# Final LayerNorm of a routed FFN: norm groups of 1, 1, 2, 4, 4 and 4 tiles, one Newton chain for the last four, two shifts directly behind an addition

## The edit

The groups from tile 4 on become (4, 8), (8, 12) and (12, 16) in place of (4, 6), (6, 8), (8, 11), (11, 14) and (14, 16). GpSimd computes five powers in place of six, VectorE one Newton chain in place of two. The shifts of groups 3 and 4 stand directly behind the additions of steps 21 and 27, ahead of the statistics there, and the applications of tiles 8 to 11 stand behind step 27, those of 12 to 15 behind step 28.

```diff
-GROUPS = [(0, 1), (1, 2), (2, 4), (4, 6), (6, 8), (8, 11), (11, 14), (14, 16)]
-POWERS = 6
-POWER_BEFORE = {0: 1, 1: 2, 3: 3, 4: 4, 6: 5}
-SHIFT_AFTER = {15: 1, 17: 2, 20: 3, 22: 4, 25: 5}
-APPLY_AFTER = {16: [1], 18: [2], 19: [3], 21: [4], 22: [5], 23: [6], 24: [7], 25: [8], 26: [9], 27: [10],
-               28: [11, 12, 13, 14, 15]}
+GROUPS = [(0, 1), (1, 2), (2, 4), (4, 8), (8, 12), (12, 16)]
+POWERS = 5
+POWER_BEFORE = {0: 1, 1: 2, 3: 3, 7: 4}
+SHIFT_AFTER = {15: 1, 17: 2}
+SHIFT_BEHIND_ADD = {21: 3, 27: 4}
+APPLY_AFTER = {16: [1], 18: [2], 19: [3], 21: [4], 22: [5], 23: [6], 24: [7],
+               27: [8, 9, 10, 11], 28: [12, 13, 14, 15]}
...
                 add(j)
+                if j in SHIFT_BEHIND_ADD:
+                    shift_3(SHIFT_BEHIND_ADD[j])
                 t = done_after(j)
```

## What the kernel has to compute

```python
x = _layernorm(x + attn(x, gamma, beta, Wqkv, Wout))      # linear attention, elu + 1
logits = x @ router_w                                     # 14 experts, each token takes one
sel = (gelu(x @ w1[e] + b1[e]) @ w2[e] + b2[e])           # e = argmax(logits), F = 256
x = x + sel * softmax(logits)[e]
x = (x - mean(x)) / sqrt(var(x) + 1e-5)                   # the second _layernorm
```

## Where the time went without the edit

| what | us |
|---|---|
| median of three runs | 110.03 (109.9 to 110.36) |
| the profiled execution's own time | 108.85 |
| its span in the profile | 107.1 |
| busy: PE, PEld, DVE, ACT, POOL | 79.6, 68.1, 64.1, 59.5, 64.3 |
| chain that ended last, whole span: PE, ACT, issue, DVE | 59%, 15%, 11%, 9% |

### Its profile

The page is one execution under the profiler, slowest core; times in us unless marked ns, Lnnn a source line. Parts: engine busy times, 40 slices in busy tenths (PEclk is TensorE's granted clock), DMA queues, the critical chain, the costliest instruction groups (busy, mean ns, idle before and its releaser), DMA issues.

```text
span 107.1 us, 2197 instructions
## 1 busy us (share of the span) xinstructions
PE 79.6 (74%) x590; PEld 68.1 (64%) x590; DVE 64.1 (60%) x270; ACT 59.5 (56%) x186; POOL 64.3 (60%) x109
## 2 busy tenths in 40 slices
PE   5988999999996983619699685878989979650000
PEld 3775979989885962416499475777879959440000
DVE  4699986746498898931002633346588585877600
ACT  0435994775498999930422525375367668454210
POOL 6778999900023969267677373730185888777770
PEclk9999999999999999965559999999999999997555
DMA  2939999400000005507543261633166101011110
GB/s 83 324 94 307 365 306 292 113 4 0 0 6 3 0 0 197 197 30 249 178 142 102 87 182 37 181 101 110 56 211 205 57 26 49 25 49 52 49 49 24
DMA packets 9818, 12.16 MB, mean 114 GB/s; under 512 B 1442, under 2 KB 7502, under 8 KB 9806
## 3 DMA queue, kind: packets, MB, share of 16 engines
q1 hardware_dynamic: 8276, 9.55, 27.2%
q0 software_dynamic: 1024, 2.11, 7.3%
q10 hardware_dynamic: 506, 0.36, 1.1%
HBM read 6.07 MB, written 2.11 MB: 76 GB/s over the span
## 4 chain that ended last, share of the span: by engine, by line
PE 59%; ACT 15%; issue 11%; DVE 9%; POOL 1%; POOLq 1%; DVEq 0%
PE ps_o L1055 18%; PE ps_k L1055 16%; PE ps_q L1055 10%; PE ps_a L1055 6%; ACT hid L720 4%; PE ps_r L1055 4%; ACT k_parts L725 3%; ACT rows L641 3%; ACT rows L653 2%; DVE acc L1005 2%; PE ps_t L1065 1%; POOLq L80 1%; DVE pre L861 1%; PE ps_t L1055 1%; PE ps_t L1171 1%
## 5 line engine op out<-in xcount | busy, mean ns | idle before, releaser
L1055 PE MATMUL ps_o<-w_sb,hid 128*128 x116 | 19.4, 291 | 6.3 <-ACT hid L720 3.9
L525 POOL DMA_INDIRECT acc<-x_rows,source x16 | 16.3, 1016 | 11.6 <-issue 4.6
L1005 DVE SCALAR_TENSOR_TENSOR acc<-ps_o,share,acc 128x128 f32 x29 | 10.2, 352 | 20.4 <-PE ps_o L1055 14.9
L1055 PEld LDWEIGHTS ps_o<-w_sb,hid 128*128 128x128 f32 x116 | 15.6, 196 | 8.3 <-issue 8.3
L544 POOL DMA_INDIRECT out<-k_parts,source x16 | 16.0, 997 | 4.6 <-issue 4.0
L397 POOL TENSOR_TENSOR rstd<-ve,exponent 128x4 f32<-128x4 f32 (+3 forms) x14 | 12.5, 895 | 8.2 <-DVE ve L1043 6.7
L720 ACT ACTIVATE hid<-ps_k,shared 128x128 f32<-128x128 f32 x28 | 8.8, 364 | 9.4 <-PE ps_k L1055 4.9
L720 ACT ACTIVATE hid<-ps_q,shared 128x128 f32<-128x128 f32 x30 | 9.4, 365 | 8.2 <-PE ps_q L1055 3.1
L1055 PE MATMUL ps_q<-xs_t,shared 128*128 (+1 forms) x60 | 11.1, 311 | 0.8 <-ACT xs_t L715 0.5
L725 ACT ACTIVATE k_parts<-acc,shift,rstd 128x128 f32<-128x128 f32 x15 | 7.1, 489 | 7.3 <-issue 4.9
L1055 PE MATMUL ps_k<-xs_t,shared 128*128 x56 | 10.2, 306 | 0.7 <-issue 0.7
(11 more groups left out here) (211 smaller groups left out, 190.3 us busy)
## 6 DMA issues: line engine op xcount, KB each, us to landing
shared<-w_sb SPq DMA_DIRECT2D x29, 129.0 KB, 2.1
w_sb<-L_ffn_w SPq DMA_DIRECT2D x1, 1792.0 KB, 7.4
x_rows<-rows SPq DMA_DIRECT2D x4, 258.0 KB, 2.1
x_sb<-L_attn_x SPq DMA_DIRECT2D x3, 256.0 KB, 4.2
acc<-x_rows,source POOLq DMA_INDIRECT x16, 2.6
out<-k_parts,source POOLq DMA_INDIRECT x16
wqkv_sb<-L_attn_Wqkv ACTq DMA_DIRECT2D x1, 192.0 KB, 4.0
x_sb<-L_attn_x SPq DMA_DIRECT2D x1, 128.0 KB, 2.4
```

Of the source, the lines that this page charges most:

```text
L525: pool.indirect_dma_start(acc[:, t, :], None, x1_rows, bass.IndirectOffsetOnAxis(ap=source[:, t:t + 1], axis=0), bounds_check=last_token, ...
L1005: dve.scalar_tensor_tensor(out=tile, in0=ps_y[j % 2], scalar=share[:].rearrange("p t e -> p (t e)")[:, bass.ds(t_of[j] * ROW + j, 1)], in1 ...
L1055: return pe.matmul(o, l, r, start=start, stop=stop)
```

## Timing with the edit

Change in run time: +2.3%.

| | before | changed |
|---|---|---|
| median of ten runs, us | 110.03 | 112.43 |
| ratio to before, 95% interval | | 1.0226 (1.0163 to 1.0289) |
| profiled execution, its span, us | 108.85, 107.1 | 113.31, 111.6 |

What follows compares the result with a forecast made beforehand. The prediction took GpSimd's queue of stores to set the end, one tile every 1.28 us. Its paths through tile 3's store and through ScalarE gave plus 1.5 and plus 2.2 us; it took 2.0, so 112.0 us, range 111.0 to 112.9.

Steps and rivals of the forecast that it cites:

- The forecast's sum: GpSimd's queue: tile 3's store at about 88.1, twelve steps and one power of 1.2 us, last store at 104.7.
- this path: GpSimd's queue from tile 3's store, starting 2.3 us later, to the last store at 104.7, plus 1.5 us.
- The late shift: Group 3's shift, ahead of tile 4's application and Gelu 23, waits for the power until 88.0; expert steps slip about 1.3 us.
- the two paths: GpSimd's queue from tile 3's store, plus 1.5 us; ScalarE's slip through step 27 to tile 8's store, plus 2.2 us.
- the later path: ScalarE's: step 27's addition at 95.5, tile 8's store near 96.4, seven more steps ending at 105.4, plus 2.2 us.

## Review

### Why the prediction was right on the time, and where its reasoning missed

The prediction was 112.0 us, slower by 2.0; measured were 112.43 and 2.4. The main cause of the measured outcome is that the larger groups make GpSimd, whose queue of 16 stores sets the end at one store every 1.28 us, wait for later steps ahead of the stores of earlier tiles. It happens at two places, and their costs add up. Merging tiles 4 to 7 alone made the kernel 0.8% slower: the power of all four stands ahead of tile 3's store and needs the variance of tile 7. Merging tiles 8 to 11 and 12 to 15 alone, with tile 8's shift behind step 27, made it 1.5% slower: tile 8's store waits for that step. In the changed kernel's profile GpSimd idles 1.92 us ahead of the power of tiles 4 to 7 and 1.56 us ahead of tile 8's store. One power is saved, but the others grew, and GpSimd's time in powers fell by 0.3 us only (12.5 to 12.2).

- GpSimd's queue sets the end, and a store costs 1.28 us. Right: a store took 0.97 us with 0.30 us ahead of it in every kernel. In the changed one tile 8's store was 3.21 us late and the last store 2.86 us; the difference is the 0.3 us that the kernel before lost at tile 14.
- The change removes one power, about 1.1 us of GpSimd's queue. Too much: three powers of 0.73, 0.73 and 0.88 us became two of 1.05 us. The forecast's sum did not use the 1.1 us.
- Tile 3's store late by 2.3 us, since the power ahead of it needs tile 7's variance. Right: 2.1 us in the changed kernel, 2.2 us with only tiles 4 to 7 merged. The Trainium skill, "PSUM — Partial Sum Buffer", section "Engine vs sequencer instructions", calls the queues of ScalarE, VectorE and GpSimd strict FIFO. The trace agrees: tile 3's store started 11.42 us after the statistics of step 13 behind the power, and 8.56 us after them when the power was moved behind it.
- The last store late by 1.5 us by this path alone. Nearly right: 1.19 us with only tiles 4 to 7 merged.
- The late shift holds up ScalarE and slips the expert steps by 1.3 us. The wait is there (1.98 us, where it was 0.84), and Gelu 23 came 1.1 us later.
- Step 27's addition comes at 95.5 us on the clock of the kernel before, that is 19.0 us after the statistics of step 13, because of that hold-up. The time was near, 19.4 us, but this is the step that failed, in its cause, and that the time came out near was in part luck. With the hold-up removed (the shift and the applications of tiles 4 to 7 moved later) step 24 was 2.5 us earlier and step 27's addition still came at 19.3 us; the kernel took 1.020 times the time of before, where the change took 1.023. And with tiles 4 to 7 left as they were and only the groups behind them merged, the addition came at 18.3 us where the same reasoning gave 17.5, and the loss was 1.5% where it gave 0.6%. What the reasoning lacked is a delay of TensorE in steps 24 to 26. In six of the seven experiments step 25's addition started 1.3 to 3.4 us behind the recorded end of its last matmul, where 0.24 us is usual. In the changed kernel's own profile that lag isn't there, but its matmuls ran at half clock, and its step 25 came within 0.03 us of where it came in three of them. The kernel before has some of the delay (0.9 us of lag at step 24), but there tile 8's store didn't wait for those steps. What delays TensorE stays open.
- Tile 8's store waits for step 27's addition. Right: with its shift moved to step 25, in the changed kernel and in the one with only tiles 8 to 15 regrouped, GpSimd's wait at tile 8's store went, and the last store started 1.2 and 0.9 us earlier in the profiles. The measured times fell by 0.6 and 0.25 points of a per cent, less than those profiles say and within the intervals, so the size of this part isn't settled. With only tiles 8 to 15 regrouped the kernel stayed 1.2% slower than before with the shift at step 25, so the larger groups cost time by themselves too: tile 7's store started 0.6 us later, since the power ahead of it needs tile 11's variance, and tile 12's waited 0.82 us for the chain of its four.
- Tile 8's store starts 0.9 us behind that addition, at 96.4 us or 19.9 us after the statistics of step 13. It was 1.2 us behind it, at 20.65.
- Of the two paths, plus 1.5 and plus 2.2 us, the prediction took 2.0. Within its own sum the later path sets the last store, so 2.2 would have followed, nearer to the 2.4 measured. The runs show two losses that add up (0.8% and 1.5%) rather than two paths of which the longer counts.
- The Newton chain of the last four tiles costs nothing. Right as the change stands (tile 12 did not wait), but only because the stores were late by then: with tile 8's store earlier, tile 12's waited 0.82 us.

TensorE's clock was not in the prediction. In the changed kernel's profile it stood at half (1.2 GHz) from 92 to 94 us, behind a gap of 1.65 us, and the four groups of matmuls from 91.46 to 95.23 us took 3.8 us in place of some 2.1. With only tiles 4 to 7 merged the same gap, 1.70 us, left the clock at full (2.4 GHz), as did a gap of 1.70 us with tile 8's shift at step 25. The Trainium skill, "TensorE: Matmul & The Clock Gate", section "What's actually happening", says that a gate sets the clock by how busy TensorE has been recently. The fall behind a gap agrees, and so does the run with tile 4 later on ScalarE, where the clock fell at 97 us behind a gap of 1.71 us; the two runs with 1.70 us and no fall show that a gap of this size needn't bring one. With filler matmuls in the gap the clock fell behind the next wait, of 1.81 us, so what it adds to the median is open.

### What to carry to other kernels

A group saves an instruction, but its first member waits for its last, and in a queue that works in order everything behind the group's operation waits too. Count that wait before counting the operation saved, and price the operation at its new size. A wait that was taken out shows the next one. With the store of tile 3 moved ahead of the power, GpSimd waited 1.01 us at tile 4's store, which needs the same power, and 2.34 us at tile 8's, and the kernel got no faster (1.034 times the time of before). With tile 8's store freed, tile 12's waited for its own group. And when a time is forecast through one of two paths, measure each half of the change alone: here both halves gave a loss, and together they made up the whole.

### What the runs showed that I had not expected

TensorE's records end well before its results are seen, twice in the last stage, in the kernel before and in the experiments (in the changed kernel's profile the halved clock stands in place of the second time). The first time is near step 20, where VectorE waits 0.8 to 1.8 us for TensorE ahead of the addition; a packet of 16 KB of instructions is on the queues at about that time (84 to 85 us before, 86 to 87 us after), but whether it has to do with the wait wasn't tried. The second time is in steps 24 to 26. There ScalarE and VectorE wait for TensorE and go on together, and no packet of instructions is on the queues. From the chain of waits of the kernel with only tiles 8 to 15 regrouped and tile 8's shift at step 25:

```profile
90.02 0.50 PE ps_q L1058 x4
90.52 1.80 PE ps_o L1058 x5
92.32 0.04 DVEq L1005
```

The other groups of four or five matmuls between 88.9 and 90.5 us of this chain take 0.50 to 0.53 us, this one 1.8. In some kernels a power of GpSimd runs at the same time, but the wait began ahead of it (with tiles 8 to 15 regrouped and the shift at step 27 ScalarE was idle from 92.0 us, and the power started at 93.04).

Step 25's addition came 17.34 to 17.39 us after the statistics of step 13 in four kernels: the changed one, and those with tile 4 later on ScalarE, with tile 8's shift at step 25 and with fillers. Step 24's addition ahead of it came anywhere from 13.12 to 15.62 us. That suggests something that these four share and that holds up step 25 whatever the steps ahead of it gain or lose, and it fits that taking out the hold-up of Gelu 23 gave nothing. What it is, no run here shows.
